# Normalised rows of a routed mixture stored once and their residual rebuilt from two scalars, both mixture passes as one stream of blocks, and a reordered setup

**Profiler page.** One profiled execution on the slowest core, in us unless ns is written; L12 is line 12 of the kernel. 1 busy time (PEld: TensorE's weight loads), 2 busy tenths in 40 slices (PEclk: granted clock), 3 DMA queues, 4 the chain that ended last, 5 costly groups with the idle time before them and its releaser, 6 DMA issues.

```text
span 2005.1 us, 45778 instructions
## 1 busy us (share of the span) xinstructions
PE 1817.9 (91%) x13636; PEld 1431.4 (71%) x13637; DVE 1676.8 (84%) x5312; ACT 1270.2 (63%) x3107; POOL 776.7 (39%) x665
## 2 busy tenths in 40 slices
PE   2368999999999999999999999999639999699996
PEld 1256777778777877887787777877427887577885
DVE  4368899999999999999999999888548888588886
ACT  2046677777777777767776777676426666466664
POOL 0001113342334232433243233434526766466665
PEclk9989999999999999999999999999769999899998
DMA  5701002121121112211211121112267777677773
GB/s 156 221 22 32 12 22 74 63 77 54 55 79 68 60 53 73 76 60 53 73 68 68 53 73 52 64 44 95 106 224 230 238 227 226 218 234 231 228 231 103
DMA packets 148905, 220.50 MB, mean 110 GB/s; under 512 B 20443, under 2 KB 105437, under 8 KB 148704
## 3 DMA queue, kind: packets, MB, share of 16 engines
q1 hardware_dynamic: 118624, 135.26, 23.3%
q0 software_dynamic: 30208, 84.33, 11.1%
HBM read 118.36 MB, written 105.35 MB: 112 GB/s over the span
## 4 chain that ended last, share of the span: by engine, by line
PE 85%; DVE 4%; SPq 3%; DMA 2%; issue 2%; ACT 1%; POOL 1%; DVEq 0%; ACTq 0%; POOLq 0%
PE D L1232 16%; PE D L1222 16%; PE D L1437 10%; PE D L1419 9%; PE D L1247 8%; PE D L1275 5%; PE D L1200 4%; PE D L1213 3%; PE D L1260 3%; PE D L1405 3%; PE D L1266 3%; PE D L1283 3%; PE D L1207 1%; SPq L408 1%; DMA hid<-in_L_ffn_w_dram 1%
## 5 line engine op out<-in xcount | busy, mean ns | idle before, releaser
L507 POOL DMA_INDIRECT choice_rows<-row_out,slot_now x256 | 250.8, 980 | 362.5 <-DVE row_out L1069 298.5
L501 POOL TENSOR_TENSOR prob<-prob,rinv 128x1024 f32<-128x1024 f32 x64 | 121.3, 1896 | 643.3 <-DVE rinv L989 437.4
L1437 PE MATMUL D<-m_w,prob 128*128 x1728 | 221.4, 275 | 17.9 <-issue 12.9
L1222 PE MATMUL D<-w_f,hid 128*128 128x256 f32 x1024 | 226.2, 379 | 0.0
L1222 PEld LDWEIGHTS D<-w_f,hid 128*128 128x128 f32 x1024 | 194.6, 190 | 29.4
L1437 PEld LDWEIGHTS D<-m_w,prob 128*128 128x128 f16 x1728 | 156.4, 97 | 76.5 <-issue 47.3
L543 POOL DMA_INDIRECT partial_sums<-x,idx x144 | 163.9, 1138 | 112.2 <-DVE x L1157 71.8
L564 ACT ACTIVATE prob<-prob,nmx 128x128 f32<-128x128 f32 x512 | 197.3, 388 | 9.4 <-DVE nmx L868 9.0
L543 POOL DMA_INDIRECT out_dram<-x,idx x144 | 161.5, 1121 | 96.4 <-DVE x L1157 56.9
L703 ACT ACTIVATE prob<-D,m_b 128x256 f16<-128x256 f32 x288 | 121.0, 471 | 120.8 <-PE D L1419 120.8
L1232 PE MATMUL D<-x2s,w_f 128*128 128x512 f16 x768 | 174.3, 384 | 0.0
(11 more groups left out here) (249 smaller groups left out, 4383.0 us busy)
## 6 DMA issues: line engine op xcount, KB each, us to landing
row_out<-choice_rows SPq DMA_DIRECT2D x36, 516.0 KB
x_in<-in_x_dram SPq DMA_DIRECT2D x32, 512.0 KB, 4.7
x_res<-in_x_dram SPq DMA_DIRECT2D x32, 512.0 KB, 3.9
x<-choice_rows SPq DMA_DIRECT2D x18, 516.0 KB
row_out<-choice_rows SPq DMA_DIRECT2D x36, 258.0 KB
row_out<-partial_sums SPq DMA_DIRECT2D x36, 256.0 KB
choice_rows<-blank SPq DMA_DIRECT2D x24, 258.0 KB
x_in<-choice_rows SPq DMA_DIRECT2D x9, 516.0 KB
```

Of the source, the lines that this page charges most:

```text
L501: return pool.tensor_tensor(prob[:, jj], prob[:, jj], rinv[:, jj].unsqueeze(2).to_broadcast([P, 8, P]), ALU.mult)
L507: pool.indirect_dma_start(out=slots[k], in_=row_out[:, g.par(), j, 0:slots[k].shape[1]], in_offset=None, out_offset=bass.IndirectOffsetOnA ...
L1222: last = pe.matmul(bank[:, j * D:(j + 1) * D], lhs[:, c, j * P:(j + 1) * P], w[:, c], start=False, stop=(j % 2 == 1 and c == chunks - 1))
L1437: last = pe.matmul(D2[:, b.par() * 512 + j * D:b.par() * 512 + (j + 1) * D], hS[:, b.par(), p, c, j * P:(j + 1) * P], m_w2[:, ds(e * ES + ...
```

**Old kernel.**

- median of 3 runs: 2005.58 us (2004.14 to 2007.79)
- the profiled execution's own time: 2006.88 us
- its span in the profile: 2005.1 us
- TensorE (PE) busy: 1817.9 us, 91%
- VectorE (DVE) busy: 1676.8 us, 84%
- ScalarE (ACT) busy: 1270.2 us, 63%
- GpSimd (POOL) busy: 776.7 us, 39%
- mean granted TensorE clock: 0.971 of full speed
- chain that ended last, by engine: PE 85%, DVE 4%, SPq 3%, DMA 2%, issue 2%

**Reference program.**

```python
x0 = layernorm(x)
h  = relu(layernorm(((2*L/lam_max - I) @ x0) @ Wc + bc) * g1 + be1)   # lam_max: largest eigenvalue of adj
x1 = h + x0
o  = softmax(where(adj > 0, q @ k.T / 8, -1e9)) @ v                   # q, k, v from x1, 4 heads
x2 = layernorm(x1 + o @ Wo + bo)
x  = x + layernorm(x2 + gelu(x2 @ W1 + b1) @ W2 + b2)                 # x: "z" in the kernel
t  = layernorm(x)                                                     # no gain, no bias
p, e = top_k(softmax(t @ router_w.T), 2)                              # weights normalised to sum 1
moe = t + sum(p[i] * (gelu(t @ w1[e[i]] + b1[e[i]]) @ w2[e[i]] + b2[e[i]]) for i in range(2))
out = x + moe
```

**Patch.** Row tables: a row of the first table loses its residual and keeps t, two scalars per token (the mean of x, and 1 + its standard deviation), the weight and the index (260 floats). ScalarE no longer writes the residual in the attention stage (4 activations a group); in the first mixture pass it rebuilds it in place as t times STDC plus MEANC (2 activations a block), after the block has been transposed. Partial sums are loaded into tiles of their own, five blocks after the row load was issued.

Mixture: the two passes are one stream of 144 blocks; the software pipeline is not drained between them. The loads of the second pass's rows start while the first pass is still going, the first load of partial sums waits for all of the first pass's scatters, and the second table's blank ends are written inside the first pass's loop.

Setup: only five weights are split there, at fixed steps of the squarings. The experts' weights (eight of the 13 pieces split in the setup before) are loaded and split in 32 pieces, one in each group's tick of the attention stage; so are the blank rows behind the tables. Group 0 is loaded and normalised during the squarings.

Attention stage: the same matmuls, in another order on every engine and with other PSUM banks; which tick of a group does what is shifted (for PE: the first graph product in tick 0, Wc, q, k and half of the scores in 1, the other half, v, the turned probabilities and half of the values in 2, ...).

```diff
+def two_passes(eng, count, depth, tick, step):
+    for k in range(2):
+        for u in range(k * count, k * count + step):
+            tick(Group(eng, u), None)
+        with eng.Fori(k * count + step, (k + 1) * count - 1, step) as i:
+            cache = {}
+            for u in range(step):
+                tick(Group(eng, u, i, cache), k)
+    for u in range(2 * count, 2 * count + depth - 1):
+        tick(Group(eng, u), None)
...
-    ID, W2C, NEXT, W1C, RES = D, D + 1, D + 2, D + 3, D + 4
-    ROW2, ROW1 = NEXT, RES + D
+    W1C, STDC, MEANC, NEXT, TC, ID, W2C = 0, 1, 2, 3, 4, D + 4, D + 5
+    FROM, WIDTH = (W1C, TC), (ID, D + 2)
...
# sync engine, setup
             sp.dma_start(A[:, :], adj).then_inc(w_loaded[0], 16)
+            sp.dma_start(x_in[:, 0], x_v[:, 0:T, :]).then_inc(x_loaded[0], 16)
+            for n, (src, _, _, _) in enumerate(JOBS):
+                sp.dma_start(staged(n), src).then_inc(stage_loaded[n], 16)
...
-            for n, (src, _, _, _) in enumerate(JOBS):
-                if n >= 2:
-                    sp.wait_ge(stage_lo, n - 1)
-                sp.dma_start(staged(n), src).then_inc(stage_loaded[n % 2], 16)
...
-            for rows_of in (*slots, partial):
-                for i in range((ROWS - DUMMY) // P):
-                    row = DUMMY + i * P
-                    sp.dma_start(rows_of[row:row + P, :], blank[:, 0:rows_of.shape[1]]).then_inc(pad_zeroed, 16)
...
# sync engine, attention stage
+                if m5.active(NG):
+                    at = piece_rows(m5)
+                    if m6.active(NG):
+                        sp.wait_ge(piece_lo, m6.n(1))
+                    expert_piece(m5, at)
...
# sync engine, mixture
+                    if b.reg is not None and k == 0 and b.off % NROW == 0:
+                        blank_end(1, ds(b.n(E - NROW), 1))
+                b = u.back(LAG)
+                if b.active(2 * NBLK) and (k == 1 or b.off >= NBLK):
+                    if b.reg is None and b.off == NBLK:
+                        for i in range(NY):
+                            sp.wait_ge(y_scattered[i], 16 * TB * NBLK // NY)
+                    row = sp.value_load(blk_row[0:1, ds(b.n(), 1)], min_val=0, max_val=ROWS - BLK)
+                    sp.dma_start(part_in[b.off % NROW], partial[ds(row, BLK), :].rearrange("(b p) f -> p b f", p=P))\
+                      .then_inc(partial_loaded[b.off % NROW], 16)
...
# ScalarE, attention stage
-                    whiten(row_out[:, m7.par(), :, 0:D], zb, shifts[:, 4], rstd[:, 4]).then_inc(t_ready, 1)
-                    whiten(row_out[:, m7.par(), :, RES:ROW1], zb, shifts[:, 4], rstd1).then_inc(r_ready, 1)
+                    whiten(row_out[:, m7.par(), :, TC:ID], zb, shifts[:, 4], rstd[:, 4]).then_inc(t_ready, 1)
+                if m5.active(NG):
+                    col = m5.n(0, P)
+                    act.wait_ge(piece_loaded, m5.n(1, 32))
+                    act.activation(m_w[:, :, 0, ds(col, P)], piece[:, :, :], ACT.Copy, scale=WS).then_inc(piece_hi, 1)
...
# ScalarE, mixture, after the gelus of the block before
+                b = u.back(1)
+                if b.active(2 * NBLK) and b.pass_of(NBLK, k) == 0:
+                    for j in range(TB):
+                        row = row_in[b.off % NROW][:, j]
+                        act.activation(row[:, TC:TC + D], row[:, TC:TC + D], ACT.Identity,
+                                       bias=row[:, MEANC:MEANC + 1], scale=row[:, STDC:STDC + 1])
...
# VectorE, setup
+            SPLIT_AT, BIAS_AT, FIRST_AT = (4, 6, 8, 10, 12), (14, 16, 18), (20, 22)
...
             for i in range(SQUARINGS):
-                split_lo()
+                if i in SPLIT_AT:
+                    split_lo()
+                elif i in BIAS_AT:
+                    split_bias(BIAS_AT.index(i), (BO, B2, BC)[BIAS_AT.index(i)])
+                elif i in FIRST_AT:
+                    first_group(FIRST_AT.index(i))
                 pe_step()
...
# VectorE, attention stage
+                    dve.tensor_copy(row_out[:, m7.par(), :, MEANC], mv[:, 4, :, 0])
+                    dve.scalar_tensor_tensor(out=std[:, :], in0=nh[:, 4], scalar=-2.0, in1=rstd[:, 4], op0=ALU.mult, op1=ALU.mult).then_inc(std_ready, 1)
+                    dve.tensor_scalar(row_out[:, m7.par(), :, STDC], std[:, :], 1.0, None, ALU.add).then_inc(std_stored, 1)
+                    dve.scalar_tensor_tensor(out=m_w[:, :, 1, ds(col, P)], in0=piece[:, :, :], scalar=WS,
+                                                 in1=m_w[:, :, 0, ds(col, P)], op0=ALU.mult, op1=ALU.subtract).then_inc(piece_lo, 1)
```

More of the change, by code:

```diff
@@ L60, in has, with pass_of @@
         return self.reg is not None or self.off >= k
+    def pass_of(self, count, known):
+        return known if self.reg is not None else self.off // count
     def active(self, stop, start=0):
@@ L85, in pipeline @@
         tick(Group(eng, u))
+def two_passes(eng, count, depth, tick, step):
+    assert count % step == 0 and depth <= step
+    for k in range(2):
[7 more added lines that the diff above has]
+        tick(Group(eng, u), None)
 def build_program(nc, x, adj, Wc, bc, g1, be1, Wq, Wk, Wv, Wo, bo, g2, be2, W1, b1, W2, b2, g3, be3,
@@ L137, in build_program @@
         eighth = sb("eighth", [P, E])
-        blank = sb("blank", [P, ROW1])
+        blank = sb("blank", [P, 2, ID])
         w_c = sb("w_c", [P, 2, KC, D], F16)
@@ L254, in build_program @@
         EIG_DVE = 3 + SQUARINGS + SQUARINGS // NORM_EVERY
-        w_loaded = [sem(f"w_loaded{i}") for i in range(3)]
-        stage_loaded = [sem(f"stage_loaded{i}") for i in range(2)]
+        w_loaded = [sem(f"w_loaded{i}") for i in range(4)]
+        stage_loaded = [sem(f"stage_loaded{i}") for i in range(5)]
+        piece_loaded = sem("piece_loaded")
+        piece_hi = sem("piece_hi")
+        piece_lo = sem("piece_lo")
         stage_hi = sem("stage_hi")
@@ L375, in staged @@
         def staged(n):
[L376 to L381, removed]
+            if n < 4:
+                return stage[:, n * KC * D:(n + 1) * KC * D].rearrange("p (a b) -> p a b", a=KC)
+            return zb[:, :, :].rearrange("p j f -> p (j f)").rearrange("p (a b) -> p a b", a=KC)
         block = ctx.enter_context(nc.Block())
@@ L400, in _, with piece_rows, expert_piece @@
                   .then_inc(w_loaded[2], 16)
[L401 to L404, removed]
-            for rows_of in (*slots, partial):
-                for i in range((ROWS - DUMMY) // P):
-                    row = DUMMY + i * P
-                    sp.dma_start(rows_of[row:row + P, :], blank[:, 0:rows_of.shape[1]]).then_inc(pad_zeroed, 16)
+            def piece_rows(g):
+                return g.n(-g.par(), P // 2), g.n(-g.par(), P // 2, DUMMY)
+            def expert_piece(g, at):
+                for i in range(2):
+                    sp.dma_start(piece[:, i], mw_rows[i][ds(at[0], P), g.par() * P:(g.par() + 1) * P])\
+                        .then_inc(piece_loaded, 16)
+                sp.dma_start(slots[g.par()][ds(at[1], P), :], blank[:, g.par(), 0:WIDTH[g.par()]]).then_inc(pad_zeroed, 16)
+                if g.par() == 0:
+                    sp.dma_start(partial[ds(at[1], P), :], blank[:, 0, TC:ID]).then_inc(pad_zeroed, 16)
             def tick(u):
-                m0, m2, m6, m7 = (u.back(k) for k in (0, 2, 6, 7))
-                if m0.active(NG):
+                m0, m2, m5, m6, m7 = (u.back(k) for k in (0, 2, 5, 6, 7))
+                if m0.active(NG, 1):
                     row = m0.n(0, T)
@@ L428, in _ @@
             sp.wait_ge(table_ready, 1)
[L429 to L441, removed]
-                if k == 1:
[L444 to L462, removed]
@@ new lines, in _, with blank_end @@
+            zeroed = NG + NG // 2
+            def blank_end(k, entry):
+                row = sp.value_load(pad_row[0:1, entry], min_val=0, max_val=DUMMY - BLK)
+                sp.dma_start(slots[k][ds(row, BLK), :].rearrange("(b p) f -> p b f", p=P),
+                             blank[:, k, 0:WIDTH[k]].unsqueeze(1).to_broadcast([P, TB, WIDTH[k]]))\
+                  .then_inc(pad_zeroed, 16)
+                if k == 1:
+                    sp.dma_start(partial[ds(row, BLK), :].rearrange("(b p) f -> p b f", p=P),
+                                 blank[:, 0, TC:ID].unsqueeze(1).to_broadcast([P, TB, D])).then_inc(pad_zeroed, 16)
@@ L465, in _ @@
+            for e in range(E):
+                blank_end(0, slice(e, e + 1))
+            sp.wait_ge(pad_zeroed, 16 * (zeroed + E))
+            two_passes(sp, NBLK, LAG + 1, moe_tick, NROW)
         @block.gpsimd
         def _(pool):
-            pool.memset(blank[:, :], 0.0)
+            pool.memset(blank[:, :, :], 0.0)
             pool.memset(ones[:, :], 1.0)
@@ L512, in tick @@
             def tick(u):
-                m0, m3, m5, m6 = (u.back(k) for k in (0, 3, 5, 6))
+                m0, m4, m6, m7 = (u.back(k) for k in (0, 4, 6, 7))
+                if m7.active(NG):
+                    scatter(m7, 2)
+                    scatter(m7, 3)
```

(185 more changed lines are left out.)

727 lines of the change are left out of this document (307 added, 420 removed).

**After the run.** The edit cost 0.55% of the run time.

The kernel with the change takes 2020.17 us (median of 4 runs, 2011.63 to 2020.37), the kernel before 2006.68 us (4 runs): a ratio of 1.0055, 95% interval 1.0043 to 1.0067. It was forecast to gain 40 us and it lost 13.5.

A forecast was written before the change was run, and what follows sets the result against it. Setup was taken as bound by waiting, the attention stage by TensorE, the mixture passes by TensorE except around their seam; -37 - 5 - 3 + 5 = -40 gave 1966 us, 1946 to 1990 in 8 of 10 cases.

The forecast's parts named there:

- 37 us gained in the setup: Setup: without waits behind expert weights and blank rows, the first graph product comes at about 54 us, not 90.98: 37 us gained.
- nothing in the attention stage: Attention stage: TensorE-bound, matmuls stay, less ScalarE work gives nothing, VectorE still fits: 0, give or take 8 us.
- 5 us at the seam of the two mixture passes: Seam between mixture passes: about 8 us lost before; one stream keeps some 5, as first partial sums await the last scatter.
- 3 us between the stages: Before the first mixture pass: fewer bytes and blank rows give 3 us.
- 5 us lost to ScalarE in the first pass: First mixture pass: two more activations bring ScalarE from 2.15 to 3.3 us a block, perhaps the limit: 5 us lost.
- The way to a slower kernel that was named: TensorE waits on nearly full VectorE, 1.5 us in 32 ticks, and ScalarE holds first pass: 2030 us; slower, chance 0.05.

**Why the prediction was wrong.**

The forecast was 1966 us, from 37 us gained in the setup, nothing in the attention stage, 5 us at the seam of the two mixture passes, 3 us between the stages and 5 us lost to ScalarE in the first pass. The kernel took 2020.17 us.

The step that failed is "TensorE bounds the attention stage, the matmuls stay, VectorE takes a little more and still fits, so 0, give or take 8 us". The stage took 59.9 us longer (1410.74 from the first graph product to the last group's t, in place of 1350.88). It put at nothing the time that VectorE waits for its own code, and it took the same matmuls to last as long in another order.

The main cause is that VectorE stood still for want of code at each jump back of its attention loop. The reordering left that loop about as long (349 instructions, 339 before) but moved its beginning ahead of a border between two 8 KB blocks of code, so that it lies in four blocks and not in three; it then loaded five blocks in every pass, where the kernel before loaded none, and stood for 5.9 us a pass (53.2 in nine), most of it in the middle of its first four statistics instructions. In the kernel before VectorE was already busy 93% of the time (745.40 of 800 us), which leaves little room to catch up. TensorE idled 3.1 us a pass and, behind nine of ten jumps, then ran 3.4 or 6.8 us at half its clock, so that a pass took 86.8 us and without the stall 81.8. With ten do-nothing instructions ahead of the loop, and no other edit, the stall was gone and the kernel took 1968.84 us in place of 2020.17; with one it stayed, 2021.01 us; and the kernel before, its loop moved onto such a border, went from 2008.09 to 2026.5 us. So 51 us of the result hang on the place of a loop in the program and not on any operation of the diff, though what a bad place costs does depend on what surrounds it: 18 us in the old order, 51 in the new. Busy times and waits of the kernel before do not show where a loop's code lies. The kernel before had a good place by chance: three blocks hold 384 instructions, so by an estimate from these counts a loop of 339 fits into three at 46 of 128 places, and one of 349 at 36. The Trainium skill states the mechanism of such a stall (Runtime: NRT & Kernel Launch, section "Instruction fetch mechanics"): code is loaded ahead in sequence, and a taken branch whose target is not in the current window forces a load before execution goes on. The trace agrees with that, 5.9 us at a jump; the page's block is 16 KiB, while the loads at VectorE's jumps are 8192 bytes each.

The way to a slower kernel that was named, TensorE waiting on a nearly full VectorE by 1.5 us in each tick, had the two engines right and the reason wrong: with the loop moved by ten instructions, VectorE is as full as before (745.51 us of 800, before 745.40) and TensorE idles 0.53 us of 800.

The other terms, read in the kernel after with those ten instructions, where the stall does not hide them:

- Setup, 37 us forecast: 39.6 measured (first graph product at 51.34 us, before at 90.98). The splits and statistics stuck out by 3 us and not by the 5 allowed for them.
- Attention stage, 0 forecast: without the stall still 12.3 us longer than before (1363.22 and 1350.88 us). A pass takes 81.8 us, before 81.07, with TensorE busy all the time in both, which makes about 8 of it in eleven passes. Nearly all of that is in two groups that take longer in the new order: in nine passes 576 score matmuls took 41.8 us and before 37.0, and 288 router matmuls 35.1 and before 33.3. Why they do is open; the rest of the 12.3 lies in the filling and draining, and was not taken apart.
- From the last group's t to the first mixture matmul, 3 us forecast: 3.1 measured (41.62 and 44.76).

The seam, 5 us forecast, gave more. Before, TensorE waited 11.29 us and then 1.46 for rows; with one stream it waits once, for VectorE, which waits 5.63 us for the first partial sums. The seam in the timelines of PE, first of the kernel before, then of the kernel after:

```profile
1744.49 1.12 PE L1405 MATMUL D<-ident,row_out 128*128 128x128 f32 x4 [11.29 <-DMA row_out<-choice_rows]
1747.06 1.12 PE L1405 MATMUL D<-ident,row_out 128*128 128x128 f32 x4 [1.46 <-DMA row_out<-choice_rows]
```

```profile
1762.95 1.89 PE L1513 MATMUL D<-x2s,m_w 128*128 128x256 f16 x8 [4.90 <-DVE x2s L1221]
```

12.75 us became 4.90, 7.9 gained. What is left is the last scatter and the load behind it. With the loop moved it is much the same: 5.03 us on TensorE, 6.04 on VectorE.

ScalarE in the first pass, 5 us forecast as lost, cost nothing that can be seen. Two activations of 0.61 us a block bring it to 179.96 us busy of 200 (128.98 before), and TensorE is busy 193.86 of 200, before 194.15. That is 0.85 us more a block where 1.18 was counted, since neighbouring activations overlap (two of them in a row took 1.10 us); an engine at 90% did not become the limit. The costliest groups of ACT from 1500 to 1700 us, with the loop moved (busy us, mean ns; idle before):

```profile
L743 ACT ACTIVATE prob<-D,m_b 128x256 f16<-128x256 f32 x120 | 50.4, 471 | 20.1 <-PE D L1515 20.0
...
L753 ACT ACTIVATE row_out<-row_out 128x256 f32<-128x256 f32 x56 | 30.8, 612 | 0.0
```

It still waits 20 us for TensorE's first product there, so TensorE sets the pace.

Without the stall the terms are -39.6 + 12.3 - 3.1 - 9.2 (the mixture, 495.18 in place of 504.42) = -39.6 us, which is what the span lost: 1965.5 in place of 2005.1. That this meets the forecast of -40 is chance: the setup gave 2.6 us more and the mixture 9.2 more than their terms, and the attention stage took 12.3 away that was forecast as nothing.

**What to carry to other kernels.**

After any edit ahead of or inside a hardware loop, look in the trace for idle time of "issue" behind the loop's first instructions, and for loads on the instruction queue in mid-loop: the loops here that ran without the stall showed none. If there are some, moving the loop by a few do-nothing instructions tells at once, and ten of them cost nothing that could be seen here. By the estimate above, a loop whose length lies just under a whole number of code blocks has few good places; that a shorter body is safer follows from it and was not run. Look also at which transfers start at the jump. On an engine that was 93% busy a stall of 5.9 us made a pass 5.0 us longer: 3.1 us of idle time on the engine behind it, and the rest fits the 41 us in ten passes that this engine then ran at half its clock.

**What the runs showed of the hardware that was not expected.**

- One instruction more or less ahead of a loop leaves the time as it is (2020.17 and 2021.01 us), ten bring it to 1968.84 us: 2.5% of the kernel's time hangs on the place of 349 instructions.
- A loop of 339 instructions (21.7 KB) in three blocks of 8 KB loads nothing in 800 us; moved into four blocks, the same loop loads all its code again in each pass, 47 blocks in that time. A little too much costs everything, not the part that does not fit. The runs do not show whether the fifth load of a pass is one ahead in sequence. The Trainium skill (Runtime: NRT & Kernel Launch, section "Instruction fetch mechanics") gives 32 KiB as the store of most engines. By that figure of the Trainium skill and the 8 KB packets, as an estimate, three blocks and one ahead would just fit and four and one ahead would not; no run here measures the store.
- The stall is not a constant: 5.9 us at a jump of the new loop, 3.2 us at one of the old loop, with the same five loads. Between the first two loads, other transfers kept the DMA engines busy for 74% to 93% of the time in the one and for 30% to 34% in the other.
- Behind an idle time of 3.06 us on TensorE its granted clock was 0.50 for 6.83 us; 32 matmuls of the second dense layer took 8.59 us there and 6.91 elsewhere in the chain. The old loop with the stall idled TensorE by 1.5 us a pass, and there the granted clock stayed at 1.00.
